# Patch-attention kernel: match image split before im2col, six transposes a block, fp32 values, 64-row result additions

**Trace summary.** How to read it: one execution, slowest core, us unless ns; L and a number is a source line. 1 busy time by engine, 2 the same in 40 slices (tenths; PEclk the granted TensorE clock), 3 DMA queues, 4 the chain that set the end, 5 groups by cost and what they waited for, 6 DMA issues and landing times.

```text
span 248.8 us, 3974 instructions
## 1 busy us (share of the span) xinstructions
PE 190.1 (76%) x1328; PEld 171.5 (69%) x1328; DVE 159.4 (64%) x327; ACT 129.9 (52%) x255; POOL 119.1 (48%) x110
## 2 busy tenths in 40 slices
PE   0197537753977497699998899999977899992384
PEld 0165436542776386599998899999867699991382
DVE  4957566328576857577765676676968763768602
ACT  5454243874577574776777767657355333230110
POOL 3537051039475766428995745599355970000000
PEclk9997558977699999999999999999999999999555
DMA  5662243470343430202231000003111100002502
GB/s 146 150 114 47 40 84 66 74 185 23 90 76 66 78 55 0 43 5 75 70 94 50 0 0 3 0 1 76 23 47 50 47 3 0 3 0 49 95 3 47
DMA packets 13316, 12.91 MB, mean 52 GB/s; under 512 B 8784, under 2 KB 10896, under 8 KB 12976
## 3 DMA queue, kind: packets, MB, share of 16 engines
q1 hardware_dynamic: 12896, 12.14, 23.2%
q10 hardware_dynamic: 400, 0.52, 0.7%
HBM read 3.91 MB, written 1.18 MB: 20 GB/s over the span
## 4 chain that ended last, share of the span: by engine, by line
PE 44%; DVE 25%; issue 10%; ACT 9%; SPq 8%; DMA 2%; ACTq 0%; DVEq 0%; POOL 0%; POOLq 0%
PE zt L788 13%; PE yt L805 9%; PE ps L768 6%; DVE negm L1255 4%; SPq L408 4%; DVE yl L1270 4%; PE pm L826 3%; SPq L414 3%; PE ps L788 3%; DVE bnst L1075 3%; DVE x L1106 3%; DVE v L1286 3%; ACT nt L989 2%; PE pm L816 2%; ACT yh L1005 2%
## 5 line engine op out<-in xcount | busy, mean ns | idle before, releaser
L591 POOL TENSOR_TENSOR nt<-nt 128x599 f32<-128x599 f32 (+1 forms) x54 | 72.7, 1347 | 60.3 <-ACT nt L997 53.9
L788 PE MATMUL zt<-ident,nt 128*125 128x128 f32 (+1 forms) x468 | 59.6, 273 | 0.1
L788 PEld LDWEIGHTS zt<-ident,nt 128*125 128x125 f32 (+1 forms) x468 | 56.9, 176 | 0.8 <-POOL nt L591 0.3
L1270 DVE TENSOR_TENSOR yl<-zt,yh 125x384 fp32r<-125x384 f32 (+1 forms) x52 | 29.0, 557 | 23.8 <-ACT yh L1005 12.2
L989 ACT ACTIVATE nt<-ps,negm 128x576 f32<-128x576 f32 x32 | 23.8, 743 | 36.0 <-DVE negm L1255 36.0
L997 ACT ACTIVATE nt<-nt,rps 128x599 f32<-128x599 f32 x36 | 28.7, 797 | 19.3 <-DVE rps L1262 19.1
L1005 ACT ACTIVATE yh<-zt 125x384 fp32r<-125x384 f32 (+1 forms) x52 | 25.1, 482 | 12.4 <-PE zt L788 12.3
L805 PE MATMUL yt<-yh,kh 125*128 125x384 f32 (+1 forms) x60 | 24.3, 405 | 8.0 <-DVE yl L1270 8.0
L1286 DVE SCALAR_TENSOR_TENSOR v<-yt,v 32x384 f32<-32x384 f32 (+3 forms) x48 | 26.3, 547 | 2.4 <-PE yt L805 0.9
L768 PE MATMUL ps<-wh,mh 128*128 128x288 f32 x64 | 16.7, 344 | 14.2 <-ACT nt L989 7.1
L1255 DVE TENSOR_REDUCE negm<-ps 128x1 f32<-128x576 f32 x32 | 24.0, 749 | 4.1 <-PE ps L768 4.0
(11 more groups left out here) (159 smaller groups left out, 354.9 us busy)
## 6 DMA issues: line engine op xcount, KB each, us to landing
nt<-nt SPq DMA_DIRECT2D x12, 285.2 KB, 3.0
x3f<-x SPq DMA_DIRECT2D x6, 288.0 KB, 4.5
vim<-mimg SPq DMA_DIRECT2D x24, 72.0 KB, 2.5
v<-mimg SPq DMA_DIRECT2D x33, 24.0 KB, 1.9
v<-x SPq DMA_DIRECT2D x2, 288.0 KB, 6.7
vim<-mimg SPq DMA_DIRECT2D x12, 48.0 KB, 2.2
x_copy<-v SPq DMA_DIRECT2D x2, 288.0 KB, 2.8
xr<-x_copy SPq DMA_DIRECT2D x4, 144.0 KB, 3.1
```

The lines of the kernel that those rows point to most:

```text
L591: pool.tensor_tensor(nt[:, dst, (to + 1) * KP + 1:(to + 1) * KP + 1 + n], nt[:, one, (row1 + 1) * KP + 1:(row1 + 1) * KP + 1 + n], nt[:, o ...
L788: last = nc.tensor.matmul(turned(sums_bank(m), n, col, JW), keys_at(tile, r + dr, n, shift), ident[:, :], start=at == 0, stop=at == len(wo ...
L1270: nc.vector.tensor_tensor(yl[0:n, blk, :].rearrange("p (h j) -> p h j", j=W), turned(sums_bank(m), n), F(yh[0:n, blk, :]).rearrange("p (h ...
```

**Starting point.**

| | us |
|---|---|
| median of 2 runs | 251.52 (250.38 to 252.66) |
| profiled execution, its own time | 250.87 |
| its span | 248.8 |
| PE busy | 190.1 (76%) |
| DVE busy | 159.4 (64%) |
| ACT busy | 129.9 (52%) |
| POOL busy | 119.1 (48%) |

**Computes.**

```python
xn = group_norm(x)                          # 32 groups of one channel
embed_w  = prelu(conv1x1(xn, Wa, ba))       # 32 channels, 48x48
match_in = prelu(conv1x1(xn, W1, b1))       # 16 channels, 48x48
ref = prelu(conv1x1(mean_pool2(xn), W2, b2))           # 16 channels, 24x24
wn = unit_norm(patches3x3(ref))             # 576 keys x 144
q  = patches3x3(match_in)                   # 2304 queries x 144
yi = softmax(10 * wn @ q.T, over the 576 keys).reshape(576, 48, 48)
yt = conv_transpose(yi, patches6x6(embed_w, stride 2), stride 2)
yd = conv3x3(yt, Wd, stride 2) + bd
x  = x + yd / 6
x  = x + dct2(group_norm(x))                # D_h @ . @ D_w.T
```

**Patch.**

- The match image is split into its high and low part once, row group by row group, before im2col (rows rounded on ScalarE, subtracted on DVE); the im2col transfers then write the high, low and ninth-tap operands in place, in three groups of chunks. The splitting of each chunk on ScalarE and GpSimd goes away.
- A tile takes every third column of a chunk. Two of the column sums are formed beforehand, one pair by GpSimd and one by DVE, and a block is turned by six transposes.
- Values and turned sums stay fp32: one fp32 product a block for three fp32r ones, and one copy a block (ScalarE for blocks 1 and 3, DVE for 0, 2 and 4) for a copy and a subtraction.
- Even and odd column taps are added in 64 rows, two operations a chunk; they are joined at the end of each image.
- The embedding of the image uses the quarters of x that are already loaded, in fp32, and three further copies of x and their split are dropped.
- The turned sums start 11 steps behind the scores.

```diff
+BEGIN = 11
...
+GROUPS = [(0, 1), (1, 3), (3, NCH)]
+GROUP_OF = [0, 1, 1, 2, 2, 2]
...
-    ("squares", 0, (0,)), ("bias_1", 0, (0,)), ("conv1", 0, (0, 1)), ("xs", 1, (0,)), ("conv1", 0, (2, 3, 4)),
-    ("mean", 1, (0,)), ("conv1", 0, (5,)), ("norm", 0, (0,)), ("conv1", 0, (6, 7)), ("inorm", 0, (0, 1)),
-    ("ninth", 0, (0,)), ("keys", 0, (0, 1)), ("split", 0, (0, 1))]
+    ("squares", 0, (0,)), ("bias_1", 0, (0,)), ("conv1", 0, (0, 1)), ("match", 0, (0,)), ("xs", 1, (0,)),
+    ("conv1", 0, (2,)), ("match", 0, (1,)), ("conv1", 0, (3,)), ("match", 0, (2,)), ("conv1", 0, (4,)), ("match", 0, (3,)),
+    ("conv1", 0, (5,)), ("match", 0, (4,)), ("norm", 0, (0,)), ("conv1", 0, (6,)), ("match", 0, (5,)),
+    ("conv1", 0, (7,)), ("match", 0, (6, 7)), ("ninth", 0, (0,)), ("inorm", 0, (0, 1)), ("keys", 0, (0, 1)),
+    ("mean", 1, (0,))]
...
-    steps = TPC * (NG + LAG)
+    steps = TPC * NG + BEGIN
...
-        yh = sb("yh", [128, KB, CHUNK], F32R)
-        yl = sb("yl", [128, KB, CHUNK], F32R)
-        kh = [sb(f"kh{b}", [128, KB, 128], F32R) for b in range(B)]
-        kl = [sb(f"kl{b}", [128, KB, 128], F32R) for b in range(B)]
+        yf = sb("yf", [128, KB, CHUNK])
+        kf = [sb(f"kf{b}", [128, KB, 128]) for b in range(B)]
         wdf = sb("wdf", [128, 128])
-        vim = sb("vim", [128, Q])
+        vh = sb("vh", [128, Q], F32R)
+        vl = sb("vl", [128, Q], F32R)
+        vr = sb("vr", [128, Q], F32R)
         v2 = sb("v2", [128, Q])
-        mh = sb("mh", [128, 2, CHUNK], F32R)
-        ml = sb("ml", [128, 2, CHUNK], F32R)
-        mr = sb("mr", [128, 2, CHUNK], F32R)
...
+        def queries(src, t, jb):
+
+            return strided(src[:, :], CHUNK * t + jb, (TPC, 128))
 
...
-        def turned(bank, rows, col=0, width=W):
-
-            return strided(bank[0:rows, :], 1 + col, (GP, ROWS), (1, width))
+        def turned(bank, rows, column):
+
+            wrap, plane = divmod(column, TPC)
+            return strided(bank[0:rows, :], PLANE * plane + 1 + wrap, (GP, ROWS), (1, JW))
+
+        def planes(bank, rows):
+
+            return strided(bank[0:rows, :], 1, (PLANE, TPC), (GP, ROWS), (1, JW))
+
+        def place_of(k):
+
+            b, i = k // NCH, k % NCH
+            return ((P0, 0), (P1, -1), (P2, -1), (P3, -1), (P4, -1), (PAIR0[b], 0))[i]
+
+        def wait_copied(eng, m):
+
+            k, blk = m // KB, m % KB
+            if blk % 2:
+                eng.wait_ge(s_ya, 2 * k + blk // 2 + 1)
+            else:
+                eng.wait_ge(s_yd, 3 * k + blk // 2 + 1)
...
             def match_patches(b):
 
-                sp.wait_ge(s_const, 6)
                 sp.wait_ge(s_mimg[b], 1)
-                for t in range(NCH):
+                pitch = mimg.shape[1]
+                for g, (t0, t1) in enumerate(GROUPS):
                     if b:
-                        sp.wait_ge(s_split, NCH * (b - 1) + t + 1)
-                    im2col(mimg, 1 + CHUNK * t, CHUNK, CHUNK, vim, v2 if b or t else None, slice(CHUNK * t, CHUNK * (t + 1)), s_mim[t])
+                        sp.wait_ge(s_sc, TPC * (NCH * (b - 1) + t1))
+                    cols, size = slice(CHUNK * t0, CHUNK * t1), CHUNK * (t1 - t0)
+                    for low, dst, done in ((0, vh, s_vh[g]), (CR, vl, s_vl[g])):
+                        for k, (dx, n) in enumerate(SHIFTS):
+                            src = F(mimg[32 * k + low:32 * k + low + CR, 1 + CHUNK * t0 + dx:1 + CHUNK * t0 + dx + size])
+                            src = bass.AP(src.tensor, src.offset, [[pitch, CR], [CHUNK, n], [1, size]])
+                            sp.dma_start(F(dst[3 * CR * k:3 * CR * k + n * CR, cols]), src).then_inc(done, 16)
+                    if b or g:
+                        at = 1 + CHUNK * (t0 + 2) + SHIFTS[2][0]
+                        for n, low in enumerate((0, 0, CR)):
+                            sp.dma_start(F(vr[CR * n:CR * (n + 1), cols]),
+                                         F(mimg[64 + low:64 + low + CR, at:at + size])).then_inc(s_vr[g], 16)
 
...
-            def query_low(b, i):
-
-                g = NCH * b + i
-                k = g % 2
-                pool.wait_ge(s_splith, 2 * g + 1)
-                link(pool.tensor_tensor(by_column_group(ml[:, k, :]), in_column_groups(vim[:, :], i),
-                                        F(by_column_group(mh[:, k, :])), ALU.subtract))
-                pool.wait_ge(s_splith, 2 * g + 2)
-                low = by_column_group(mr[32:48, k, :])
-                pool.tensor_tensor(low, in_column_groups(v2[32:48, :], i), F(low), ALU.subtract).then_inc(s_split, 1)
-                pool.wait_ge(s_split, g + 1)
+            def pair(k):
+
+                if k >= 2:
+                    pool.wait_ge(s_zt, KB * (k - 1))
+                place, dr = place_of(k)
+                at = (dr + 1) * KP + 1
+                pool.tensor_tensor(nt[:, COLS + 2 * (k % 2), at - 1:at + KP * HL], nt[:, place, at - 1:at + KP * HL],
+                                   nt[:, place + 1, at:at + KP * HL + 1], ALU.add).then_inc(s_pair, 1)
+                pool.wait_ge(s_pair, k + 1)
+
+            def odd_taps(b, _):
+
+                pool.memset(v2[2 * C * b + C:2 * C * (b + 1), :], 0.0).then_inc(s_apart[b], 1)
+                pool.wait_ge(s_apart[b], 1)
 
...
+                if name in TURNED and jb == 1:
+                    pair(NCH * b + TURNED.index(name))
...
             def embed(b, i):
 
                 pe.wait_ge(s_wst[b], 1)
-                pe.wait_ge(s_xl[b], i + 1)
+                pe.wait_ge(s_x4[b], 16 * 4)
                 o = misc("emb", b, i)
-                v = x3[:, HALFQ * i:HALFQ * (i + 1)].rearrange("p (i u j v) -> p i u j v", u=2, j=WL, v=2)
-                for n in range(4):
-                    at = C * (3 - n)
-                    last = nc.tensor.matmul(o[:, 0:HALF], wsta[:, at:at + 128], v[:, :, n // 2, :, n % 2],
-                                            start=n == 0, stop=n == 3)
+                v = x4[b][:, :].rearrange("p (i u j v) -> p i u j v", u=2, j=WL, v=2)
+                for r in range(2):
+                    for n in range(4):
+                        at = C * (3 - n)
+                        last = nc.tensor.matmul(o[:, REFQ * r:REFQ * (r + 1)], wa4[:, 2 * i + r, at:at + 128],
+                                                v[:, :, n // 2, :, n % 2], start=n == 0, stop=n == 3)
                 last.then_inc(s_mf, 1)
 
...
             def scores(t):
                 g, jb = t // TPC, t % TPC
-                b, k = g // NCH, g % 2
-                cols = slice(128 * jb, 128 * (jb + 1))
-                pe.wait_ge(s_split, g + 1)
-                if g % NCH == 0 and jb == 0:
+                b, i = g // NCH, g % NCH
+                if i == 0 and jb == 0:
                     pe.wait_ge(s_w[b], 2)
                 if t > 1:
                     pe.wait_ge(s_ex, t - 1 if t < FILL else t)
-                pairs = ((mh, wh), (mh, wl), (ml, wh), (mr, wr))
-                for n, (m, w) in enumerate(pairs):
-                    for i in range(2):
-                        last = nc.tensor.matmul(scores_of(t)[:, i, 0:HALF], m[:, k, cols], w[b][:, HALF * i:HALF * (i + 1)],
+                gr = GROUP_OF[i]
+                passes = ((vh, wh, s_vh[gr]), (vh, wl, s_vh[gr]), (vl, wh, s_vl[gr]), (vr, wr, s_vr[gr]))
+                for n, (m, w, landed) in enumerate(passes):
+                    if jb == 0 and i == GROUPS[gr][0]:
+                        pe.wait_ge(landed, 48 * (b + 1))
+                    for h in range(2):
+                        last = nc.tensor.matmul(scores_of(t)[:, h, 0:HALF], queries(m, i, jb), w[b][:, HALF * h:HALF * (h + 1)],
                                                 start=n == 0, stop=n == 3)
                 last.then_inc(s_sc, 1)
 
             def turn(k, blk):
 
-                b, i = k // NCH, k % NCH
+                b = k // NCH
                 n, r = KEYS[blk], KROWS * blk
                 m = KB * k + blk
                 if blk == 0:
-                    pe.wait_ge(s_add, NSUMS * b + SUMS_FOR[i])
+                    pe.wait_ge(s_pair, k + 1)
+                    pe.wait_ge(s_other, k + 1)
                 if m >= FLUSH + 3:
-                    pe.wait_ge(s_yl, m - 3)
+                    wait_copied(pe, m - 4)
                 elif m >= 2:
-                    pe.wait_ge(s_yl, m - 1)
+                    wait_copied(pe, m - 2)
                 if m < 2 or FLUSH < m < FLUSH + 3:
                     pe.wait_ge(s_ex, FILL if m < 2 else NT)
-                place, dr = ((P0, 0), (P1, -1), (P2, -1), (P3, -1), (P4, -1), (PAIR0[b], 0))[i]
-                work = [(place + jb, JW * jb + dj, -dj) for jb in range(TPC) for dj in (0, -1, 1)]
-                for at, (tile, col, shift) in enumerate(work):
-                    last = nc.tensor.matmul(turned(sums_bank(m), n, col, JW), keys_at(tile, r + dr, n, shift),
+                place, dr = place_of(k)
+                first, second = COLS + 2 * (k % 2), COLS + 2 * (k % 2) + 1
```

(230 more changed lines are left out.)

158 lines of the change are left out of this document (50 added, 108 removed), and 2 rows, old and new, of the table BEHIND_PE.

**Estimate beforehand.** The prediction took TensorE to set the pace where the change acts most. Gains of 12, 6 and 2 to 3 us against costs of 4 and 2 to 3 were summed to about 15 from 251.5: 237 us, range 227 to 247.

**Effect.** Run time went up by 3.3%.

The kernel became slower: 259.15 us (median, 258.2 to 261.06) against 251.24 us for the kernel before, measured beside it; the ratio is 1.0326, 95% interval 1.029 to 1.0363. The prediction was 237 us, in a range of 227 to 247. Times of runs are medians of all runs of a kernel; the ratios and their intervals leave out slow runs, those over 1.5% above the fastest of their kernel, so that a median and a ratio can differ a little.

The account below looks back on a forecast made before the run.

Parts of the forecast that it names:

- a new wait behind the last copy: DVE's column pair, between a chunk's last copy and the next chunk's first transposes: part of a 2 to 3 us cost.
- an fp32 embedding: Embedding of the image in fp32: about 2 us on TensorE, counted within a joint cost of 2 to 3 us.
- the longer flush: Two more steps of lag in the flush, counted within a joint cost of 2 to 3 us.
- Its case for slower: Pair additions and buffers stall TensorE 1.5 us a chunk, longer split delays first scores by 6: 256 us, chance 0.09.
- a tile of scores was taken over at 1.05 us unchanged: Scores in each chunk: three tiles at 1.05 us, 3.15 us a chunk, both before and after the change.
- the forecast gain of 1.0 us a chunk: Chunks with TensorE setting the pace: 10.7 us becomes 9.7; 12 us over twelve chunks, flush included.
- A block turned by six transposes: Turning a block on TensorE: 0.65 us where nine transposes took 0.98, five blocks a chunk.
- the fp32 product: Value product of a block on TensorE: about 0.65 us, 0.13 more than the three fp32r products it replaces.
- the flush, which was to gain with the chunks: The flush was included in the 12 us gained over twelve chunks.
- The early stage: From 80 to 90 us, DVE and GpSimd near 8: x copies and chunk splitting leave, row splitting enters; 6 us gained.
- the first image's preparation: Start of the kernel: the first image pays about 4 us before its patches can leave.
- the end would be 2 to 3 us shorter: After the last product: two additions of 0.55 us fewer, and four statistics move ahead; 2 to 3 us gained.

**Why the prediction was wrong.**

**The main cause: DVE's new pair addition stood at the wrong place of its queue.** In the kernel after, DVE adds the second column pair of the next chunk only after the last copy of the present one, and at two chunks after a joining of even and odd taps as well, and TensorE cannot turn the next chunk without it. The timeline of the kernel after around the first such gap (start us, us, engine, line, operation, idle time before it):

```profile
164.09 0.70 DVE L1284 COPY yf<-zt 100x384 f32<-100x384 f32 x1
...
164.82 1.88 DVE L1320 TENSOR_TENSOR v<-v 32x1504 f32<-32x1504 f32 x1
...
165.20 4.59 POOL L628 TENSOR_TENSOR nt<-nt 128x624 f32<-128x624 f32 x2
166.74 1.76 DVE L1295 TENSOR_TENSOR nt<-nt 128x600 f32<-128x600 f32 x1
...
168.60 1.61 PE L827 MATMUL zt<-ident,nt 128*125 128x128 f32 x6 [3.04 <-issue]
```

The pair (L1295) ends at 168.50 and TensorE starts at 168.60. Such gaps came at 165.6 (3.0 us), 182.1 (2.1), 195.3 (2.1) and 205.8 us (1.5), each ended within 0.1 us of the end of the same addition. With the pair addition moved one step earlier and nothing else changed, the kernel took 249.45 us instead of 259.15 (ratio to the kernel before 0.9918, interval 0.9885 to 0.9951, instead of 1.0326), and the granted clock from 160 to 186 us was 1.00. A third buffer for the other pair addition, GpSimd's, gave 258.48 us, so that it was not buffers.

About 10 us was the price of that place. The four gaps make 8.6 us. The clock cost some 6 more, an estimate from the rows of the chain that ended last: the mean granted clock from 160 to 193 us was 0.84, that is, part of the stretch at 1.2 GHz, and behind the first gap a turned block, a product, a block and a tile of scores took 1.61, 1.28, 1.28 and 1.87 us instead of 0.66, 0.65, 0.66 and 1.45; the second and third gap were followed by such pieces too, the fourth was not. Against this, TensorE has 4.6 us of other waits between 160 and 206 us when the pair is moved.

The rows also say why the pair was late. At the chunks before the first gap it was just in time: it ended at 131.53, 143.28 and 154.36 us, and TensorE began the next chunk's first block at 131.62, 143.38 and 154.49. In the first two gaps a joining of taps (L1320) stood ahead of it (1.88 us at 164.8 and 0.93 at 181.4), and the pair itself took 1.0 us longer than the 0.76 elsewhere, beside additions of GpSimd; the two together are the gap. In the last two, behind the last scores, no joining stands ahead, and the last copy and the pair fill the gap. Moving the joining alone was not tried.

The prediction did name the pair as a new wait behind the last copy, but priced it, with an fp32 embedding and the longer flush, at 2 to 3 us, counted neither the joining ahead of it nor the clock behind it, and gave slower a chance of 0.09. Its case for slower had this addition stall TensorE at every chunk and by its buffers; it was four chunks, and the place. The prediction's sums are off too, without deciding anything: its terms (12 and 6 gained, 4 lost, 2 to 3 either way) make 14 us and not 15, and those of its slower case (18 us of stalls and 6 of delay against the 12 gained) about 263 us and not 256.

**The second cause: a tile of scores was taken over at 1.05 us unchanged.** The prediction read that from the kernel before, though the change lets a tile take every third column, so that the scores' stationary operand is read with a step of three fp32 elements. A tile then took 1.45 us, a load 281 ns on average (222 with adjacent columns in the same kernel). That alone turns the forecast gain of 1.0 us a chunk into a loss: 11.1 us a chunk (scores at 138.49 and at 149.62 us) where the kernel before needed 10.9 by its chain:

```profile
139.63 1.14 PE ps L768 x8
...
150.51 1.13 PE ps L768 x8
```

With adjacent columns as operand, the same work otherwise, the kernel took 253.2 us (ratio 1.015, 1.0055 to 1.0246), and with the pair addition out of the way as well 243.04 (0.9701, 0.9628 to 0.9775). The opposite edit on the kernel before cost 1.6% (ratio 1.0162, 1.0074 to 1.0249), with a tile at 1.41 us. So the step was worth 4 to 7 us here by the ratios. 36 tiles times 0.40 us would make 14, but the first dozen tiles stand in a stage in which TensorE also waits for other engines, and there the extra time hardly shows (DVE's maximum of tile 12 started at 92.2 us with the step and at 91.6 without).

The Trainium skill, on the page "TensorE: Matmul & The Clock Gate", section "LDWEIGHTS (loading the stationary operand)", lets the time of a load depend on its number of columns alone. The runs here differ: 128 columns took 197 ns adjacent and 270 at a step of three, in the kernel before with that index alone changed, and the measurement decides.

**What held.** A block turned by six transposes was forecast at 0.65 us and took 0.66; the fp32 product at 0.65 and took 0.65. With both costs undone (adjacent columns, both pair additions out of the way) a chunk took 9.74 us, forecast 9.7, and the stage from tile 12 to tile 35, the last, took 86.1 us instead of 94.8, where a gain of 1.0 us a chunk over 23 steps makes 87.1. Transposes and products were priced rightly. That kernel's 243.04 us lie in the forecast range, 6 us above the 237. Most of the rest is the flush, which was to gain with the chunks and took 38.1 us there (before 37.3), and the end, below.

**What failed besides.** The early stage was to give 6 us and the first image's preparation to cost 4. Hardly any of either came: the first maximum stood at 37.8 us (before 37.5), tile 12 at 92.2 (before 93.1), so 54.4 us between them instead of 55.6. The stage has two more steps without turned sums, TensorE worked at a mean granted clock of 0.75 there (before 0.90), and a tile of scores took up to 2.3 us. No run tried this stage by itself, so why the rest of the 6 us did not come stays open. That the end would be 2 to 3 us shorter was wrong too. The chain that ended last, kernel after, behind the last copy:

```profile
233.38 0.67 DVE yf L1284
...
234.08 1.73 DVE v L1320
...
235.83 0.56 DVE bnst L1326
...
237.59 0.56 DVE bnst L1326
...
238.18 0.56 DVE v L1310
...
239.36 0.95 DVE v L1320
```

Between the joining of taps (L1320) and the last result additions stand four statistics, 235.83 to 238.15. They were moved ahead of the additions, but not ahead of the last copy, so that all of it runs in a row after it. The two joinings, 1.73 and 0.95 us, are new in this row and stood in no term of the forecast; they outweigh the two additions of 0.55 us that left. From the end of the last copy to the end of the kernel it took 24.4 us, before 23.7.

**What to carry to other kernels.**

When an operation is handed to an engine with a queue in order, price its place, not its length: ask which instruction ahead of it ends last, and who waits at the other end. When a change alters the index of an operand, take no price over from before, not even for the instruction whose shape is the same. And a short gap of TensorE can cost more than its length, if the granted clock behind it is the lower one: in the kernel after that was so behind a gap of 2.05 us, and behind one of 2.04 us with the pair moved it was not. Read the clock behind each gap.

**What was not expected of the hardware.**

The step of the stationary operand: in the kernel before a load took 197 ns at a step of one fp32 element and 270 at three, in the kernel after 222 and 281, means that hold an early stage at a granted clock of 0.75 (in the kernel before 0.90). What in the load makes it slower was not tried.

DVE and GpSimd held each other up. In the kernel after, DVE's pair addition took 0.76 to 0.81 us at eight chunks, 1.22 and 1.24 at two, and 1.76 and 1.72 at the first two gaps, where GpSimd's additions ran beside it; the two additions of GpSimd in the timeline above took 4.59 us, mostly 2.82 elsewhere. Sometimes GpSimd alone was held up: beside a pair of DVE of 0.76 or 0.77 us its own pair took 1.96 to 2.30 us at three chunks, instead of 1.25. The Trainium skill, "GPSIMD Engine Reference", section "8. Key points", says that the two share their interfaces to SBUF and contend when DVE has two inputs in SBUF, as the pair and the joining have; the trace agrees. The 1.0 us more of the pair lengthened the first two gaps by about 1 us each.

A copy of a turned block that reads planes and writes every third column took 686 ns on ScalarE and 687 on DVE; the copy and the subtraction before, which wrote adjacent columns, took 483 and 557. Reading and writing were not tried apart.
